# A state-space block with routed experts on one core: mean products moved to GpSimd, exponentials with a ScalarE bias, slot positions kept in PSUM, expert weights unpacked beside the first batch's preparation

## The chip, the cores and the metric

One Trainium2 chip, one of its cores. The metric is the device time of one execution in microseconds, lower is better. The engines are called PE (TensorE), DVE (VectorE), ACT (ScalarE), POOL (GpSimd) and SP (SyncE, which here only issues DMAs).

## The reference, cut to what matters

Two layers follow each other. The first is a Mamba-like block over 16 sequences of 512 tokens with 128 features, 256 inner channels and 16 states:

```
h = layer_norm(x); xs, res = split(h @ in_proj_w)          # 256 + 256 channels
xs = silu(causal_conv4(xs)); delta = softplus(...)
for each state n:  h_n[t] = exp(delta*A_n)[t] * h_n[t-1] + (delta*xs*B_n)[t]
y = sum_n h_n * C_n + xs*D;  x1 = (y * silu(res)) @ out_proj_w + x
```

The second sends each of the 8192 tokens to its 4 best of 16 experts. Their weights come packed as 4-bit codes with one scale for 32 values:

```
xn = layer_norm(x1); logits = xn @ router.T + bias; top 4, probs = softmax(top values)
expert e: glu = clamp(xn @ Wg) * sigmoid(..); y = ((clamp(xn @ Wu) + 1) * glu) @ Wd + bias
out = sum over the 4 experts of probs * y, with layer norm and residual
```

## The kernel before, in words

The program has three phases, each a block in which every engine runs its own list of instructions in order, held together by semaphores.

**Setup** (`setup_phase`). SP loads the packed expert weights first and the block's own weights (counted by `w_in`, 16 DMAs) after them. DVE unpacks the codes in three parts (gate, up, down): eight integer instructions, then two products for each of 4 chunks into `wq`; PE transposes each of the 12 chunks (8 transposes of 128x128) and ACT stores it to `w_all`. Then DVE prepares the block's own weights (`ow`, `wc`, `xpw3`, `dg`). The next phase begins when all of this is done.

**Mamba** (`mamba_phase`). A prologue prepares batch 0: DVE statistics, ACT normalisation, PE projections, ACT evacuations, softplus. Then come 16 batches of 16 slots, slot n being state n. In a slot, DVE does `scan(n)`, the recurrence over 128x1024 elements (L857), then what `light` gives it, then `drive(n+1)`, the product for the next scan (L846), then what `heavy` gives it. ACT makes the decay `dA` three slots ahead. POOL multiplies the state with C (`scaled_state`, L741) into a ring of four, and PE adds it up in PSUM (`gather_state`) three slots later. `scan(n)` may not start before POOL has read `hs` of slot n-4.

In the gaps of batch b the engines also prepare batch b+1 and b+2 (`pre_*`) and finish batch b-1 (`post_*`), each step in a fixed slot. Those on DVE that matter here: `post_y` (gate with silu, reads all of `pY`) in slot 2 ahead of the drive; `post_xn` (m3 = -mean * rstd, 128x4 elements, L888) in slot 9; `post_top` and `post_hot` (the four best and a one-hot table; `dl` = top - max, L920) in slot 13, with `pre_delta` of the next batch behind them; `pre_norm` (mr1 = -mean * rstd, 128x8, L825) in slot 14; `post_sum` in slot 15 ahead of the drive; `post_slots` (hp = hot * pos, 128x256, L952, then its sum, weights and slots) and `post_lo` behind it. ACT's `post_exp` turns `dl` into exponentials.

POOL also scatters the rows of batch b-2 to their experts: 16 indirect DMAs, one in each slot behind `scaled_state`. Before the first one of each of four groups (k) it rewrites ids and weights in the rows and so must wait until the group ahead has landed (`sc_done`). After the last slot POOL writes padding, and scatters the last two batches, 32 DMAs in its own order. The next phase begins when these have landed.

**Experts** (`expert_phase`): 144 tiles of 256 rows, then a combine. The diff doesn't touch it.

Of the kernel before, what the change touches and what calls it, by code (L numbers as in the profile page):

```python
# [24 lines left out]
P = 128  # L25
# [19 lines left out]
def build(nc, x, norm_w, norm_b, in_w, conv_w, conv_b, xp_w, dt_w, dt_b, a_log, d_par, out_w,  # L45
# [5 lines left out]
    with ExitStack() as ctx:  # L51
        def sb(name, shape, dt=F32):
# [24 lines left out]
        setup_phase(nc, keep, g_blk, g_scl, u_blk, u_scl, d_blk, d_scl, g_bias, u_bias, norm_w,  # L77
                    norm_b, in_w, conv_w, conv_b, xp_w, dt_w, dt_b, a_log, d_par, out_w, rt_w,
                    rt_b)
        mamba_phase(nc, keep, x, d_bias, rows_d, x1_d, c_d)  # L80
# [3 lines left out]
def setup_phase(nc, keep, g_blk, g_scl, u_blk, u_scl, d_blk, d_scl, g_bias, u_bias, norm_w,  # L84
                norm_b, in_w, conv_w, conv_b, xp_w, dt_w, dt_b, a_log, d_par, out_w, rt_w, rt_b):
    ident, identb, w_all = keep["ident"], keep["identb"], keep["w_all"]
    with ExitStack() as ctx:
# [3 lines left out]
        def sem(name):  # L91
            return ctx.enter_context(nc.semaphore(name))

        CB = CW // 2
        codes = sb("codes", [P, CHUNKS * CB], U8)
        scl8 = sb("scl8", [P, CHUNKS * 32], U8)
        codes_w, scl_w = codes[:].bitcast(U32), scl8[:].bitcast(U32)
        scl32 = sb("scl32", [P, CHUNKS * 32], I32)
        part = sb("part", [P, 4, CB], U32)
        lo8, hi8 = sb("lo8", [P, CHUNKS * CB], U8), sb("hi8", [P, CHUNKS * CB], U8)  # L100
        wq = sb("wq", [P, 2, CW], BF16)
        ow_sum, ow_done = sb("ow_sum", [P, HALF]), sem("ow_done")
        cw = sb("cw", [P, DI, TAPS])
        wps = [ctx.enter_context(nc.psum_tensor(f"wps{i}", [P, CW], BF16)) for i in range(2)]
        loaded, loaded_g, loaded_u, loaded_d, made, link, quant, turned, stored = (
            sem(n) for n in ("loaded", "loaded_g", "loaded_u", "loaded_d", "made", "link",
                             "quant", "turned", "stored"))
        w_in, a_exp, sel_made = sem("w_in"), sem("a_exp"), sem("sel_made")
        NW = 16
        LOADS = (4, 4, 2)  # L110
# [3 lines left out]
        def _(sp):  # L114
            for m, (blk, scl, done) in enumerate(((g_blk, g_scl, loaded_g),
                                                  (u_blk, u_scl, loaded_u))):
                for h in range(FH):
                    dst = codes_w[:, m * CB:(m + 1) * CB].rearrange(
                        "p (e h c) -> p e h c", e=NE, h=FH)[:, :, h, :]
                    sp.dma_start(dst, blk[:, h * P:(h + 1) * P, :].rearrange("e p c -> p e c")  # L120
                                 ).then_inc(done, 16)
                    dst = scl_w[:, m * 32:(m + 1) * 32].rearrange(
                        "p (e h c) -> p e h c", e=NE, h=FH)[:, :, h, :]
                    sp.dma_start(dst, scl[:, h * P:(h + 1) * P, :].rearrange("e p c -> p e c"),
                                 allow_slow_non_contiguous=True).then_inc(done, 16)
            sp.dma_start(codes_w[:, 2 * CB:].rearrange("p (e c) -> p e c", e=NE),
                         d_blk.rearrange("e p c -> p e c")).then_inc(loaded_d, 16)
            sp.dma_start(scl_w[:, 64:].rearrange("p (e c) -> p e c", e=NE),
                         d_scl.rearrange("e p c -> p e c")).then_inc(loaded_d, 16)
            for dst, src in ((keep["bg"], g_bias), (keep["bu"], u_bias)):  # L130
                for h in range(FH):
                    sp.dma_start(dst[:].rearrange("p (e h) -> p e h", h=FH)[:, :, h:h + 1],
                                 src[:, h * P:(h + 1) * P].rearrange("e (p o) -> p e o", o=1),
                                 allow_slow_non_contiguous=True).then_inc(loaded, 16)

# [17 lines left out]
            sp.wait_ge(loaded, 4 * 16)  # L153
# [47 lines left out]
        def _(dve):  # L201
            words = [loaded_g, loaded_u, loaded_d]
            W = 4 * CB // 4
            steps = 0

            def step(ins):
                ins.then_inc(link, 1)

            for m in range(3):


                dve.wait_ge(words[m], 16 * LOADS[m])
                w = codes_w[:, m * W:(m + 1) * W]
                lo, hi = (t[:].bitcast(U32)[:, m * W:(m + 1) * W] for t in (lo8, hi8))
                if m:
                    dve.wait_ge(link, steps)
                tmp = [part[:, i, 0:W] for i in range(4)]
                step(nc.vector.tensor_scalar(tmp[0], w, 0x07070707, 2, ALU.bitwise_and,
                                             ALU.logical_shift_left))
                step(nc.vector.tensor_scalar(tmp[1], w, 0x08080808, 4, ALU.bitwise_and,  # L220
                                             ALU.logical_shift_left))
                step(nc.vector.tensor_scalar(tmp[2], w, 2, 0x1c1c1c1c, ALU.logical_shift_right,
                                             ALU.bitwise_and))
                step(nc.vector.tensor_scalar(tmp[3], w, 0x80808080, None, ALU.bitwise_and))

                sc = scl32[:, m * 128:(m + 1) * 128]
                step(nc.vector.tensor_copy(sc, scl8[:, m * 128:(m + 1) * 128]))
                dve.wait_ge(link, steps + 4)
                step(nc.vector.tensor_tensor(lo, tmp[0], tmp[1], ALU.bitwise_or))
                step(nc.vector.tensor_tensor(hi, tmp[2], tmp[3], ALU.bitwise_or))  # L230
                dve.wait_ge(link, steps + 5)
                step(nc.vector.tensor_scalar(sc, sc, 23, None, ALU.logical_shift_left))
                steps += 8
                dve.wait_ge(link, steps)
                for c in range(4 * m, 4 * m + 4):
                    u = c % 2
                    if c >= 2:
                        dve.wait_ge(turned, c - 1)
                    pair = wq[:, u, :].rearrange("p (b k t) -> p b k t", k=16, t=2)
                    scale = scl32[:, c * 32:(c + 1) * 32].bitcast(F32).rearrange(  # L240
                        "p (b o) -> p b o", o=1).to_broadcast([P, 32, 16])
                    for t, src in enumerate((lo8, hi8)):
                        last = nc.vector.tensor_tensor(
                            pair[:, :, :, t],
                            src[:, c * CB:(c + 1) * CB].bitcast(F8).rearrange(
                                "p (b k) -> p b k", k=16), scale, ALU.mult)
                    last.then_inc(quant, 1)
# [32 lines left out]
        def _(pe):  # L280
            pe.wait_ge(made, 3)
            for c in range(CHUNKS):
                u = c % 2
                pe.wait_ge(quant, c + 1)
                if c >= 2:
                    pe.wait_ge(stored, c - 1)
# [15 lines left out]
def mamba_phase(nc, keep, x, d_bias, rows_d, x1_d, c_d):  # L302
# [10 lines left out]
    with ExitStack() as ctx:  # L313
# [194 lines left out]
        def _(act):  # L508
# [210 lines left out]
            for n in range(AHEAD):  # L719
                decay(0, 0, n)  # L720
# [1001 lines left out]
```

## Time and profile before

| | |
|---|---|
| time before, median of 3 (range) | 1887.13 us (1885.18 to 1892.24) |
| the profiled execution, its own time | 1888.46 us |
| its span, first to last instruction | 1886.6 us |
| mean granted clock of PE | 0.898 of full speed |
| busy share of the span, from the page | DVE 85%, PE 78%, POOL 64%, ACT 53% |

The profile page gives each engine's busy time over the span; the trace gives every instruction with its start, its duration, and what ended the idle time ahead of it. A row of a timeline reads: start in us, duration in us, engine, line, operation, tile written and tiles read, shapes, count. An instruction that waits inside the engine for something that is no semaphore shows a long duration, not idle time.

### The profile page before, as it was taken

Reading aid. Unit: us, or ns where it says so; the run is one execution under the profiler, and the core shown is the slowest. Engines: PE = TensorE matmul, PEld = TensorE weight load, DVE = VectorE, ACT = ScalarE, POOL = GpSimd, SP = SyncE. Lnnn points to the kernel's source line nnn. Section 1 sums busy time; section 2 is a strip of 40 time slices with the busy share of each in tenths; the row PEclk is TensorE's granted clock in tenths of the full one; section 3 lists DMA queues with packets and bytes.
Section 4 is the critical chain, followed back from the end, with each engine's and each line's share of the span. In section 5 each row is a group of like instructions: output and inputs, shape, how many; then the busy total and the mean of one; then the engine's idle time right before and its main releaser. Section 6 shows DMA issues by size and latency. Waiting matters only on the chain. (4 is left out here: it accounts for less than half of the span.)

```text
span 1886.6 us, 27151 instructions
## 1 busy us (share of the span) xinstructions
PE 1469.5 (78%) x6976; PEld 839.7 (45%) x6976; DVE 1598.2 (85%) x2487; ACT 1001.3 (53%) x1795; POOL 1205.3 (64%) x979
## 2 busy tenths in 40 slices
PE   2687887787877978778787788765059999999967
PEld 2233333333332333333333333322049998999932
DVE  6299999999999999999999999998537777777747
ACT  3565564654645546455465654542136666676611
POOL 2065577676776767667776677776647766677720
PEclk8799898888988989888898888989579999999989
DMA  5112122221222222222122222221323443444468
GB/s 56 62 68 84 55 100 74 100 81 70 100 82 93 78 70 102 74 97 80 70 102 76 97 78 77 89 91 49 115 81 115 119 116 113 119 119 119 123 216 296
DMA packets 138864, 184.25 MB, mean 98 GB/s; under 512 B 47152, under 2 KB 113468, under 8 KB 130432
## 3 DMA queue, kind: packets, MB, share of 16 engines
q1 hardware_dynamic: 108768, 136.10, 23.0%
q0 software_dynamic: 21504, 42.26, 6.5%
q10 hardware_dynamic: 8448, 4.20, 0.7%
q8 instruction: 63, 1.03, 0.2%
q14 instruction: 81, 0.66, 0.1%
HBM read 127.98 MB, written 56.59 MB: 98 GB/s over the span
## 5 line engine op out<-in xcount | busy, mean ns | idle before, releaser
L741 POOL TENSOR_TENSOR hc<-hs_wd,cs_bd 128x1024 f32<-128x1024 f32 x256 | 603.5, 2358 | 269.3 <-DVE hs_wd L857 259.5
L857 DVE TENSOR_TENSOR_SCAN hs_wd<-dA,pD 128x1024 f32<-128x1024 f32 x256 | 584.7, 2284 | 6.8
L1161 PE MATMUL pY<-hc,ident 128*128 128x512 f32 x1024 | 560.4, 670 | 2.8 <-POOL hc L741 2.8
L1372 POOL DMA_INDIRECT expert_out<-yo,xr x288 | 289.2, 1004 | 128.9 <-issue 95.0
L846 DVE TENSOR_TENSOR pD<-du,pB 128x1024 f32<-128x1024 f32 x256 | 313.2, 1224 | 17.5
L769 POOL DMA_INDIRECT expert_rows<-rows,slu x256 | 269.4, 1052 | 85.3 <-issue 44.5
L616 ACT ACTIVATE dA<-delta,a_neg 128x512 f32<-128x512 f32 x256 | 183.2, 716 | 240.0 <-DVE hs_wd L857 139.7
L1161 PEld LDWEIGHTS pY<-hc,ident 128*128 128x128 f32 x1024 | 214.8, 214 | 204.8 <-issue 192.9
L1152 PE MATMUL pB<-bcs,sel 96*128 96x512 bf16 x256 | 107.6, 421 | 244.2 <-DVE pD L846 243.6
L1433 DVE TENSOR_SCALAR ut<-pU,bu 128x256 f32<-128x256 f32 x288 | 126.5, 479 | 128.2 <-PE pU L1501 127.9
L1152 PEld LDWEIGHTS pB<-bcs,sel 96*128 96x128 bf16 x256 | 25.5, 100 | 377.8 <-DVE pD L846 338.9
L619 ACT ACTIVATE dA<-delta,a_neg 128x511 f32<-128x511 f32 x256 | 180.8, 706 | 0.0
L1517 PE MATMUL pO<-hs_wd,it 128*128 x1152 | 175.4, 288 | 0.0
L1517 PEld LDWEIGHTS pO<-hs_wd,it 128*128 128x128 f32 x1152 | 151.8, 192 | 3.3
L1386 ACT ACTIVATE xT<-pX 128x768 bf16<-128x768 bf16 x144 | 116.8, 811 | 57.6 <-PE pX L1482 57.6
L1103 PE MATMUL pP<-hT,wc 128*128 128x512 f32 x256 | 128.7, 628 | 1.6 <-ACT hT L547 0.9
L1403 ACT ACTIVATE sg<-pG,bg 128x256 f32<-128x256 f32 x288 | 121.1, 471 | 7.6 <-PE pG L1501 6.4
L1501 PE MATMUL pG<-xT,w_all 128*128 128x256 bf16 x864 | 119.2, 275 | 4.0 <-issue 1.8
L1482 PE MATMUL pX<-identb,xr 128*128 128x128 bf16 x864 | 72.7, 221 | 62.5 <-DMA xr<-expert_rows 62.5
L1501 PE MATMUL pU<-xT,w_all 128*128 128x256 bf16 x864 | 118.5, 274 | 0.0
L1394 ACT ACTIVATE yo<-pO,xr 128x128 f32<-128x128 f32 x144 | 52.9, 368 | 118.8 <-PE pO L1517 118.8
L1446 DVE SCALAR_TENSOR_TENSOR it<-ut,sg 128x512 f32<-128x512 f32 x144 | 99.8, 693 | 5.0
(189 smaller groups left out, 1962.2 us busy)
## 6 DMA issues: line engine op xcount, KB each, us to landing
cs_bd<-c_rows SPq DMA_DIRECT2D x64, 1024.0 KB, 4.8
xr<-expert_rows SPq DMA_DIRECT2D x144, 194.0 KB
yk<-expert_out SPq DMA_DIRECT2D x16, 1024.0 KB, 8.0
expert_out<-yo,xr POOLq DMA_INDIRECT x288
xa<-in_L_attn_x_dram SPq DMA_DIRECT2D x16, 256.0 KB, 2.7
xb<-in_L_attn_x_dram SPq DMA_DIRECT2D x16, 256.0 KB, 3.2
x_mid<-x1s SPq DMA_DIRECT2D x16, 256.0 KB, 2.3
expert_rows<-rows,slu POOLq DMA_INDIRECT x256, 2.5
```

Of the source, the lines that this page charges most:

```text
L616: nc.scalar.activation(buf[:, 0:L], delta[:, p, 0:L], ACT.Exp, scale=a_neg[:, 0, n:n + 1])
L619: nc.scalar.activation(buf[:, L + 1:], delta[:, p, L + 1:], ACT.Exp, scale=a_neg[:, 1, n:n + 1]).then_inc(S["da_ready"], 1)
L741: nc.gpsimd.tensor_tensor(hc[:, n % RING].rearrange("p (h l) -> p h l", h=HALF), hs[:, n % RING].rearrange("p (h l) -> p h l", h=HALF), cs ...
L769: nc.gpsimd.indirect_dma_start(rows_d, bass.IndirectOffsetOnAxis(ap=slu[:, p, c:c + 1], axis=0), words[:, j, :], None).then_inc(S["sc_done ...
L846: nc.vector.tensor_tensor(pD[:].rearrange("p (h l) -> p h l", h=HALF), du[:, p], pB[n % 2][:].rearrange("p (o l) -> p o l", o=1).to_broadc ...
L857: nc.vector.tensor_tensor_scan(hs[:, n % RING], dA[:, n % RING], pD[:], 0.0, ALU.mult, ALU.add).then_inc(S["h_done"], 1)
L1103: last = mm(pP[:], wc[:, k, h * P:(h + 1) * P], hT[:, k:k + L], start=(k == 0), stop=(k == TAPS - 1))
L1152: mm(pB[n % 2][:], sel[:, n, :], bcs[:, p], start=True, stop=True).then_inc(S["b_ps"], 1)
L1161: last = mm(pY[:, h * L:(h + 1) * L], ident[:], hc[:, n % RING, h * L:(h + 1) * L], start=(n == 0), stop=(n == NS - 1))
L1372: nc.gpsimd.indirect_dma_start(yk_d, bass.IndirectOffsetOnAxis(ap=ids[:, u, sx, ID:ID + 1], axis=0), yo[:, u % 4, sx, :], None, bounds_che ...
L1501: last = mm(ps[q][:, h * TILE:(h + 1) * TILE], w_all[:, bass.ds(m * 4 * CW + (e * FH + h) * P, P)], xT[:, u % 4, part * TILE:(part + 1) * ...
L1517: last = mm(dst, it[:, q, h * TILE + sx * P:h * TILE + (sx + 1) * P], wd32[:, bass.ds((e * FH + h) * DM, DM)], start=False, stop=(h == FH ...
```

## The change

Four edits, all in the first two phases.

1. **Mean products on POOL.** `pre_norm` and `post_xn` leave DVE. POOL makes each as two instructions (`pre_shift` in slot 11, `post_shift` in slot 8, the latter waiting for ACT's `xr_ready`), and for the last batch `post_shift(NB - 1)` stands ahead of the padding and of the last scatters. The scatters are re-spread: in a group of four slots POOL issues 2, 1, 1 and 0 of them.
2. **Exponentials with ACT's bias.** `dl` goes; ACT negates the maximum and runs four exponentials with it as bias.
3. **Slot positions in PSUM.** `pos` is written to a free part of `pQ`; `hp` and its sum `slf` move ahead of the drive of slot 15. `post_y` moves behind the drive of slot 2.
4. **Unpacking in the Mamba phase.** The packed weights are loaded at the start of the Mamba phase; DVE unpacks them between the statistics of batch 0 and of batch 1; PE's transposes and ACT's stores of chunks 0 to 11 stand in slots 6 (two), 8 (two), 10 (two) and 12 (six) of the preparation of batch 0. The buffers borrow `hs`, `hc` and `pD`, so POOL's first `scaled_state` waits for the last transpose and DVE's first drive for the last store.

```diff
+        UNPACKED = {6: (0, 1), 8: (2, 3), 10: (4, 5), 12: range(6, CHUNKS)}
 ...
             def post_exp(b):
-                act.wait_ge(S["d_ready"], b + 1)
-                nc.scalar.activation(ex[:], dl[:], ACT.Exp).then_inc(S["ex_ready"], 1)
+                act.wait_ge(S["top_ready"], b + 1)
+                nc.scalar.activation(nmax[:], top[:, :, 0], ACT.Copy, scale=-1.0
+                                     ).then_inc(S["nm_ready"], 1)
+                act.wait_ge(S["nm_ready"], b + 1)
+                for j in range(JT):
+                    last = nc.scalar.activation(ex[:, j], top[:, j, 0:TOPK], ACT.Exp,
+                                                bias=nmax[:, j:j + 1])
+                last.then_inc(S["ex_ready"], 1)
 ...
+            def pre_shift(b, p):
+                pool.wait_ge(S["r12_ready"], b + 1)
+                nc.gpsimd.tensor_tensor(mr1[:, p], mv[...mean...], rr1[:, p], ALU.mult)
+                pool.wait_ge(S["shift"], b + 1)
+                nc.gpsimd.tensor_scalar(mr1[:, p], mr1[:, p], -1.0, None, ALU.mult
+                                        ).then_inc(S["m12_ready"], 1)
+            def post_shift(b):            # the same for m3, waits for xr_ready
 ...
             def batch(b, p):                                   # POOL
                 for n in range(NS):
                     scaled_state(b, n)
+                    if n == 8 and not early(b, 1):
+                        post_shift(b - 1)
+                    if n == 11 and not late(b, 2):
+                        pre_shift(b + 2, p)
                     if not early(b, 2):
-                        scatter(b - 2, p, n // JT, n % JT)
+                        k, j = n // JT, n % JT
+                        if j == 0:
+                            scatter(b - 2, p, k, 0)
+                            scatter(b - 2, p, k, 1)
+                        elif j < JT - 1:
+                            scatter(b - 2, p, k, j + 1)
 ...
+            pre_shift(0, 0)
+            pre_shift(1, 1)
+            pool.wait_ge(S["turned"], CHUNKS)
             schedule(pool, batch)
+            post_shift(NB - 1)
             pool.wait_ge(S["silu_ready"], NB)
             nc.gpsimd.memset(pad, 0.0).then_inc(S["pad_made"], 1)
 ...
             def light(b, p, n):                                # DVE
-                    if n == 2:
-                        post_y(b - 1, 1 - p)
 ...
             def heavy(b, p, n):
-                    if n == 9:
-                        post_xn(b - 1)
+                    if n == 2:
+                        post_y(b - 1, 1 - p)
 ...
-                if n == 14 and not late(b, 2):
-                    pre_norm(b + 2, p)
 ...
             pre_stats(0, 0)
-            pre_norm(0, 0)
+            unpack()
+            (the two bias instructions of the expert weights)
             pre_stats(1, 1)
-            pre_norm(1, 1)
             pre_delta(0, 0)
+            dve.wait_ge(S["stored"], CHUNKS)
             drive(0, 0, 0)
             schedule(dve, batch)
```

## Rows read from the trace of the kernel before

**Rows 1.** Windows: length, busy PE PEld DVE ACT POOL (count), PEclk, DMA, GB/s.
```profile
0.00:39.20 39.20, 11.97 (x96) 8.92 (x96) 31.09 (x64) 13.58 (x14) 11.64 (x24) 0.88 0.59 54
39.20:86.26 47.06, 24.10 (x44) 8.76 (x44) 6.51 (x21) 23.32 (x37) 0.23 (x3) 0.72 0.17 53
86.26:1308.00 1221.74, 962.08 (x2632) 416.63 (x2632) 1163.66 (x1402) 663.42 (x1121) 860.11 (x607) 0.90 0.24 82
1308.00:1387.66 79.66, 6.82 (x45) 5.18 (x44) 32.45 (x72) 10.03 (x14) 44.11 (x58) 0.56 0.29 99
```

**Rows 2.** Groups by line, DVE, the 16 batches: busy us, mean ns | idle before.
```profile
L857 DVE TENSOR_TENSOR_SCAN hs_wd<-dA,pD 128x1024 f32<-128x1024 f32 x256 | 584.7, 2284 | 6.8
L846 DVE TENSOR_TENSOR pD<-du,pB 128x1024 f32<-128x1024 f32 x256 | 313.2, 1224 | 17.5
L888 DVE SCALAR_TENSOR_TENSOR m<-mv,rr 128x4 f32<-128x4 f32 x15 | 24.7, 1646 | 0.0
L920 DVE TENSOR_TENSOR dl<-top 128x16 f32<-128x16 f32 x15 | 24.3, 1623 | 0.0
L952 DVE TENSOR_TENSOR hp<-hot,pos 128x256 f32<-128x256 f32 x15 | 19.0, 1270 | 0.0
L825 DVE SCALAR_TENSOR_TENSOR mr<-mv,rr 128x8 f32<-128x8 f32 x14 | 16.3, 1161 | 0.0
```

**Rows 3.** Timeline of one batch, slot 9: POOL and DVE.
```profile
573.64 2.36 POOL L741 TENSOR_TENSOR hc<-hs_wd,cs_bd 128x1024 f32<-128x1024 f32 x1
573.87 2.16 DVE L888 SCALAR_TENSOR_TENSOR m<-mv,rr 128x4 f32<-128x4 f32 x1
```

**Rows 4.** The same batch, slot 13.
```profile
591.73 2.71 DVE L920 TENSOR_TENSOR dl<-top 128x16 f32<-128x16 f32 x1
592.04 2.36 POOL L741 TENSOR_TENSOR hc<-hs_wd,cs_bd 128x1024 f32<-128x1024 f32 x1
```

**Rows 5.** Waits of DVE in the 16 batches: total us, times, longest.
```profile
DVE y L864 <- PE pY L1161: 18.7, 10, 2.9
```

**Rows 6.** The next batch, slots 0 to 2: PE and DVE.
```profile
613.27 3.16 PE L1161 MATMUL pY<-hc,ident 128*128 128x512 f32 x4
618.62 1.88 PE L1161 MATMUL pY<-hc,ident 128*128 128x512 f32 x4
620.54 1.22 DVE L864 TENSOR_TENSOR y<-xsr,pY 128x1024 f32<-128x1024 f32 x1 [1.58 <-PE pY L1161]
```

**Rows 7.** Groups by line, POOL, the 16 batches.
```profile
L759 POOL TENSOR_SCALAR rows<-rows 128x4 uint32<-128x4 uint32 x42 | 10.2, 243 | 67.1 <-DMA expert_rows<-rows,slu 67.1
```

**Rows 8.** Timeline of setup and prologue.
```profile
18.38 1.37 SPq L137 DMA_DIRECT2D wx<-in_L_attn_in_proj_w_dram  x1
26.55 1.09 SPq L137 DMA_DIRECT2D rtb<-n_L_ffn_router_bias_dram  x1
26.77 0.41 DVE L218 TENSOR_SCALAR part<-codes 128x512 uint32<-128x512 uint32 x1
29.69 0.73 DVE L243 TENSOR_TENSOR wq<-lo,scl 128x512 bf16<-128x512 fp8e4 x1
34.77 0.42 DVE L254 TENSOR_REDUCE ow_sum<-ow 128x2 f32<-128x256 f32 x1
77.34 1.02 PE L1128 MATMUL pP<-dr,dtw 128*128 128x512 f32 x2
```

**Rows 9.** Behind the last slot: scatters of batch 14 and 15, `xr_ready` between.
```profile
1309.83 1.04 POOL L769 DMA_INDIRECT expert_rows<-rows,slu  x1 [0.82 <-POOL rows L761]
1317.59 0.20 ACT L627 ACTIVATE rr<-lnv 128x4 f32<-128x4 f32 x1
1352.96 0.98 POOL L769 DMA_INDIRECT expert_rows<-rows,slu  x1 [0.82 <-POOL rows L761]
1380.13 0.96 POOL L769 DMA_INDIRECT expert_rows<-rows,slu  x1 [0.30 <-issue]
```

**Rows 10.** The same stretch: `hp` while POOL runs only scatters.
```profile
1327.33 0.42 DVE L952 TENSOR_TENSOR hp<-hot,pos 128x256 f32<-128x256 f32 x1
```

More of the change, by code:

```diff
@@ L92, in sem @@
             return ctx.enter_context(nc.semaphore(name))
[L94 to L101, printed above, removed]
-        ow_sum, ow_done = sb("ow_sum", [P, HALF]), sem("ow_done")
[L103 to L108, printed above, removed]
+        cw = sb("cw", [P, DI, TAPS])
+        ow_sum, ow_done = sb("ow_sum", [P, HALF]), sem("ow_done")
+        made, w_in, a_exp, sel_made = (sem(n) for n in ("made", "w_in", "a_exp", "sel_made"))
         NW = 16
-        LOADS = (4, 4, 2)
         block = ctx.enter_context(nc.Block())
@@ L201, in _ @@
         def _(dve):
[L202 to L247, printed above, removed]
@@ L404, in mamba_phase @@
         pP, pQ = bank("pP"), bank("pQ")
-        names = """w_pool xa_in xb_in x1_ready x1_out
+        g_blk, g_scl, u_blk, u_scl, d_blk, d_scl, g_bias, u_bias = moe
+        CB = CW // 2
+        raw = keep["hs_wd"][:]
+        codes_w = raw.bitcast(U32)[:, 0:1536]
+        scl_w, scl8 = raw.bitcast(U32)[:, 1536:1632], raw.bitcast(U8)[:, 6144:6528]
+        scl32 = raw.bitcast(I32)[:, 1632:2016]
+        part = raw.bitcast(U32)[:, 2016:4064].rearrange("p (i c) -> p i c", i=4)
+        raw = hc[:].rearrange("p r l -> p (r l)")
+        lo8, hi8 = raw.bitcast(U8)[:, 0:6144], raw.bitcast(U8)[:, 6144:12288]
+        wq = raw.bitcast(BF16)[:, 6144:8192].rearrange("p (u c) -> p u c", u=2)
+        wps = [pD[:, i * L:(i + 1) * L].bitcast(BF16) for i in range(2)]
+        w_all = keep["w_all"]
+        LOADS = (4, 4, 2)
+        UNPACKED = {6: (0, 1), 8: (2, 3), 10: (4, 5), 12: range(6, CHUNKS)}
+        names = """loaded loaded_g loaded_u loaded_d link quant turned stored w_pool xa_in xb_in x1_ready x1_out
             pre var_ready r1_ready r12_ready m12_ready h_ready hT_ps hT_ready xs_ps xs_ready res_ps
@@ L717, in _ @@
                 pre(0, 0, slot)
-                norm(1, 1, slot)
+                for c in UNPACKED.get(slot, ()):
+                    store_weights(c)
+            pre_r1(1, 1)
             for n in range(AHEAD):
                 decay(0, 0, n)
+            pre_norm(1, 1)
             schedule(act, batch)
@@ L1265, in batch, with turn_weights @@
                     second_of(b, p, n, pre, post)
+            def turn_weights(c):
+                u = c % 2
+                pe.wait_ge(S["quant"], c + 1)
+                if c >= 2:
+                    pe.wait_ge(S["stored"], c - 1)
+                for t in range(CW // P):
+                    last = nc.tensor.transpose(wps[u][:, t * P:(t + 1) * P],
+                                               wq[:, u, t * P:(t + 1) * P], identb[:])
+                last.then_inc(S["turned"], 1)
             pe.wait_ge(S["w_pool"], 3)
@@ L1270, in _ @@
                 second_of(-1, 1, slot, True, False)
+                for c in UNPACKED.get(slot, ()):
+                    turn_weights(c)
             spread_b(0, 0, 0)
```

204 lines of the change are left out of this document (117 added, 87 removed).

## The prediction, made blind

> **What bounds the kernel now.** I read the page's first part first: DVE is busy for 85% of the span, more than any other engine. But that mixes three phases, so the windows come next [rows 1]. They part the span into setup (39.2 us), the prologue of the Mamba phase up to the first scan (47.1), the 16 batches (1221.7), what follows them up to the first expert tile (79.7), and the experts (the remaining 498), which the diff leaves alone. In the batches DVE is busy 1163.7 of 1221.7 us, 95%, with PE at 79%, POOL at 70% and ACT at 54%: there a microsecond taken from DVE is a microsecond of time, as long as nothing else takes its place. In the prologue no engine is busy for more than half: it is a chain from engine to engine. Behind the batches DVE ends early and POOL's 32 scatters set the end.
>
> The groups by line say what DVE does in the batches [rows 2]. Scan and drive are 898 us and their durations are their sizes. The reader should stop at the small ones: a product of 128x4 elements takes 1646 ns on average, one of 128x16 takes 1623, one of 128x8 1161, while the 128x256 product takes 420 ns where POOL runs nothing but scatters [rows 10]. The timeline shows why [rows 3]: POOL's product over 128x1024 elements ran from 573.64 to 576.00, DVE's tiny `m` was issued at 573.87 and ended at 576.03. In slot 13 the same [rows 4]: `dl` ends at 594.44, POOL's product at 594.40. A DVE instruction that reads two tiles of SBUF stands still until POOL's instruction is over. The drive (second input in PSUM) and the scan (likewise) keep 1224 and 2284 ns throughout [rows 2], so an input in PSUM escapes it. The Trainium skill says this too (SBUF — State Buffer, Who interferes with whom: whichever of the two starts first holds a shared pair of ports and the other fully blocks). The trace agrees.
>
> The last item is `y`: 18.7 us of idle time for PE, 10 times in 15 batches, 2.9 at most [rows 5]. In the example PE ran its four `gather_state` matmuls at 3.16 us instead of 1.88, mostly on the lower of its two clock levels (1.2 GHz), fell behind, and DVE stood idle for 1.58 us [rows 6].
>
> **The change part by part,** against the profiled execution's own 1888.5 us (span 1886.6 and 1.9 around it).
>
> *m3 off DVE.* 15 in the batches, 24.7 us [rows 2]. Behind it stands a scan, which POOL doesn't hold up, so the wait goes and isn't handed on. Issue overlaps: an instruction in between costs its duration less about 0.2 us, so 24.7 - 15 x 0.2 = **-21.7**. POOL pays twice about 0.25 us and a link between them, some 0.7 (nearest row: 243 ns for 128x4 [rows 7]).
>
> *mr1 off DVE.* 14, 16.3 us; behind it too stands a scan. 16.3 - 14 x 0.2 = **-13.5**.
>
> *dl off DVE.* Its 24.3 us look like the largest gain, and I give it almost nothing. What holds it is POOL's product of slot 13, and behind `dl` stand further two-tile products (`hot`, `rest`, `delta`, `du`). I laid POOL's queue out from slot 8 on with the new order: 2.3 us for a product, 1.2 for one more scatter, 2.3 for the rewriting and first scatter of a group, 0.7 for each mean product. It reaches the product of slot 13 about 3.1 us after the scan of that slot ended (2.9 in the batch of [rows 4]). DVE wants `hot` 2.65 us after that scan (1.5 for the light part, 1.15 for the drive); `hot` slips in ahead, and `rest` waits about 1.9 us instead. Only the instruction itself goes: 15 x 0.16, and I write **-1** since the collision may be somewhat longer. Bounds: +8 (each collision a full 2.36 us) to -24 (none).
>
> *pos in PSUM, hp ahead of the drive.* `hp` (19.0 us for 15) has then an input in PSUM and is not held; I take the 0.42 of [rows 10] plus 0.05 for PSUM (the drive, an input in PSUM, shows no more than its elements). 19.0 - 15 x 0.47 = 12.0, less 0.1 each for the new link to `slf`: **-10.5**. `wts`, now the first two-tile product behind the drive, comes 2.2 us or more after the scan, when POOL's 2.36 us are nearly over. Bounds: 0 (wts inherits it all) to -12.
>
> *post_y behind the drive.* Each of the 10 waits is covered for one drive, 1.23 us: **-12.3**, 6.4 remain. Bounds: 0 to -18.7.
>
> *Exponentials on ACT.* Five short instructions for one, about +1 us in slot 14, where DVE asks for the result more than 4 us later. Nothing; without this cover it would be 15.
>
> *What is queued behind POOL's new waits.* `post_shift` waits for `xr_ready`, which in the example comes inside POOL's product of slot 8. Behind it stand the scatters and the next products, for which `scan(n+4)` and PE wait. A lag of 3 us is far from the 10 or so after which the ring of four is empty. The group waits of 67.1 us for landings [rows 7] go, since the free fourth slot covers them, but POOL's idle time was worth nothing. DVE now comes to `post_top` about 2 us earlier against PE and ACT, which had some 3 us in hand: **+2** for waits on `lg`, bounds 0 to +15.
>
> *Setup and prologue.* Setup keeps its 16 DMAs, issued in 27.6 - 18.4 = 9.3 us, plus some 2.5 to land, and DVE's last part, 34.8 to 39.0 [rows 8]: 16.6 instead of 39.2, -22.6. The prologue becomes longer: 0.6 for the mean product on POOL in two steps; two transposes and stores ahead of the silu, 2.6; two transposes of chunks ahead of B and C, 2.5 with the store. So `dt` (ended at 78.4 [rows 8]) ends at 61.5. From there the unpacking sets the pace, since DVE may fill chunk 7 only when PE, behind `dt`, has turned chunk 5: 2.1 for two turns, 1.4 for a chunk, 2.9 for the integer part (26.77 to 29.69 [rows 8]), four chunks in 5.0 (29.69 to some 34.7): 11.4. Then bias, statistics of batch 1, `delta`, `du`, the drive: 5.5. That is 17 instead of 7.9: +9. First scan at 78.7 instead of 86.3: **-7.5**, bounds -12 (PE on its upper level through the chain, at a granted 0.72 now [rows 1]) to -2.
>
> *Behind the batches.* POOL began its scatters at 1309.8; it now waits for `xr_ready` at 1317.8 [rows 9], then makes m3 and the padding: the first scatter 11 us later. Some of it comes back: the 16 scatters of batch 14, amid DVE's and SP's work, took 43 us until the first of batch 15, whose own 16 took 28 [rows 9]; a start 11 us later misses part of that work. **+7**, bounds +3 to +12.
>
> Sum: -21.7 - 13.5 - 1 - 10.5 - 12.3 + 2 - 7.5 + 7 = -57.5, 1888.5 - 57.5 = **1831 us**. The profiled execution lies 1.3 us above the median of the runs shown, within their spread, so I don't shift it.
>
> **The rivals.** *A, the forecast,* 1812 to 1848, chance 0.64. *B, the collisions are handed on*: POOL, later by the mean products and double scatters, holds up more two-tile products in slots 13 and 15, and `lg` comes late. Slots 13 and 15 then give +8 and 0 instead of -11.5, lg +10: 1831 + 28 = 1859. For it: they stand in one queue; against: slot 15 has 2.2 us of cover. 0.17. *C, the new order also frees slot 13* and PE, idle for shorter stretches, keeps its upper level so that all of `y`'s wait goes: -20 and -6, 1805. Against it: the lag worked out above. 0.10. *D, ScalarE or POOL becomes the limit, so that the change doesn't do what it says*: waiting for `xr_ready` behind the silu and its table loads, POOL lags beyond its ring; each further us costs 15. At some 4 us per batch the gain is gone: 1885. 0.03. *F, the mean products win nothing*: if a small POOL product held DVE as long as `m` was held, scans would start no earlier, and the sum loses 21.7 + 13.5: 1866. Against it: `m` was held for what remained of a 2.36 us product [rows 3], and the small ones last about 0.25. 0.02. The Trainium skill leans to this side (Perfetto Trace Analysis, Optimizing Scalar/DVE Operations: moving work between the two might not help, as they share a read port). *E, the other side: PE's clock.* PE is busy 962 of 1222 us at a granted 0.90 [rows 1]. If the denser program is granted less, PE's busy time grows as the inverse; at 0.70 it is 1237 us and longer than the whole stretch is now. With nothing gained there, and setup and tail cancelling, that is 1903. It decides below about 0.75 (962 x 0.90 / 0.75 = 1154, about the forecast's own length of the batches). For it: `gather_state` at 3.16 [rows 6]; against: PE's work stays the same and its load only grows from 79 to 83%. 0.04.
>
> **How the numbers follow.** The range runs from C's figure to B's, 1806 to 1860, and holds all of A and most of B and C. A measurement of this kernel tells about 0.5% (9.4 us) from no change: faster 0.93 (A, B, C, F), same 0.03 (D), slower 0.04 (E).
>
> **What would show it.** No L888 or L825 on DVE; scans still 2284 ns; `hp` near 0.47 us; a long `rest`, `hot` or `du` in slot 13 in most batches (wrong if none: then C); `y` idle near 6 us; the batches 1221.7 - 57 = 1165 us; first scan near 79; first expert tile's transpose 7 us later against the last scan. A scan waiting for POOL would mean D, a granted clock under 0.8 E.

## The result, and the profile after

The changed kernel takes 1823.99 us (median of 4 runs, 1823.29 to 1826.46) against 1889.68 us (1885.18 to 1896.12) for the kernel before on the same chip: a ratio of 0.9652, 95% interval 0.962 to 0.9685. The forecast was 1831 with a range of 1806 to 1860. The total lies 7 us from it, but several of its terms were further off, and their errors cancel in part.

The windows of the changed kernel, over setup, prologue, batches, what follows them, and experts (columns as in [rows 1]):

```profile
0.00:15.60 15.60, 0.00 (x0) 0.00 (x0) 4.12 (x14) 1.51 (x2) 10.71 (x24) 1.00 0.38 80
15.60:74.74 59.14, 33.03 (x140) 16.24 (x140) 29.91 (x70) 33.34 (x46) 1.86 (x7) 0.86 0.40 51
74.74:1236.00 1161.26, 939.94 (x2628) 407.27 (x2628) 1119.28 (x1357) 672.71 (x1185) 865.11 (x664) 0.91 0.25 87
1236.00:1325.00 89.00, 8.44 (x49) 5.87 (x49) 33.29 (x73) 10.66 (x18) 43.69 (x60) 0.55 0.27 88
```

Against [rows 1] the first scan starts at 74.74 instead of 86.26 (-11.5). From the first scan to the start of the last it takes 1156.5 us instead of 1215.4 (-58.8), and from there to the first expert transpose 93.7 instead of 86.9 (+6.9). The experts are as before (497.4 against 498.1). DVE is still the bound of the batches, busy for 96% of them.

The groups by line of DVE in the batches (busy us, mean ns | idle before), which answer to [rows 2] and, for `y`, to [rows 5]:

```profile
L832 DVE TENSOR_TENSOR_SCAN hs_wd<-dA,pD 128x1024 f32<-128x1024 f32 x256 | 584.8, 2284 | 7.3
L821 DVE TENSOR_TENSOR pD<-du,pB 128x1024 f32<-128x1024 f32 x255 | 312.0, 1224 | 21.2 <-DVE hs_wd L832 2.8
L891 DVE CAST topf<-topi 128x16 f32<-128x16 uint32 x15 | 21.3, 1418 | 0.0
L863 DVE TENSOR_TENSOR rest<-xn,rows 128x512 f32<-128x512 f32 x15 | 18.7, 1246 | 0.0
L810 DVE TENSOR_TENSOR du<-delta,xsr 128x1024 f32<-128x1024 f32 x15 | 18.4, 1225 | 0.5
L839 DVE TENSOR_TENSOR y<-xsr,pY 128x1024 f32<-128x1024 f32 x15 | 18.2, 1214 | 0.0
L894 DVE TENSOR_TENSOR hot<-iota_e,topf 128x256 f32<-128x256 f32 x15 | 17.3, 1156 | 0.5
L918 DVE TENSOR_TENSOR hp<-hot,pQ 128x256 f32<-128x256 f32 x14 | 5.8, 411 | 0.0
L931 DVE TENSOR_TENSOR wts<-ex,rc 128x16 f32<-128x16 f32 x14 | 2.3, 161 | 0.0
```

`m`, `mr` and `dl` are gone, scan and drive are what they were, `hp` has its free length and `y` waits for nothing. But look at slot 13. `topf`, a conversion of 128x16 elements that took 162 ns each before (2.4 us for 15), now takes 1418; `hot` was 6.8 us and is 17.3; `rest` was 12.6 and is 18.7. The timeline of one batch shows the hold, DVE's rows among POOL's:

```profile
637.12 0.96 POOL L737 DMA_INDIRECT expert_rows<-rows,slu  x1 [0.30 <-issue]
637.44 3.07 DVE L891 CAST topf<-topi 128x16 f32<-128x16 uint32 x1
638.11 2.36 POOL L687 TENSOR_TENSOR hc<-hs_wd,cs_bd 128x1024 f32<-128x1024 f32 x1
640.54 0.42 DVE L894 TENSOR_TENSOR hot<-iota_e,topf 128x256 f32<-128x256 f32 x1
```

`topf` ends at 640.51, POOL's product at 640.47. Of the 15 batches `topf` is held in 7 (six times for 3.05 to 3.07 us), `hot` in 4 (3.12 to 3.23) and `rest` in 4 (2.67 to 2.88): one of the three in each batch. By the Trainium skill (SBUF — State Buffer, Who interferes with whom) whichever of the two engines issues first holds the shared pair of ports and the other fully blocks, and the same section counts a cast, though it has one input, among the VectorE instructions that can take that pair. The trace agrees that a cast is blocked (3.07 us against 0.17). The order doesn't come out by the two instructions alone: `topf` was issued 0.67 us ahead of the product and was blocked all the same, but 0.32 us behind the start of the scatter's issue (more on this in the last section).

Prologue and tail of the changed kernel, from the timeline:

```profile
64.52 5.04 DVE L978 TENSOR_TENSOR hc<-hc,hs_wd 128x512 bf16<-128x512 fp8e4 x8
70.93 1.20 DVE L807 SCALAR_TENSOR_TENSOR delta<-zt,az 128x1024 f32<-128x1024 f32 x1
1247.59 0.20 POOL L707 TENSOR_TENSOR m<-mv,rr 128x4 f32<-128x4 f32 x1 [11.62 <-ACT rr L559]
1250.46 1.06 POOL L737 DMA_INDIRECT expert_rows<-rows,slu  x1 [0.82 <-POOL rows L729]
1325.00 0.82 PE L1506 MATMUL pX<-identb,xr 128*128 128x128 bf16 x6 [67.82 <-DMA xr<-expert_rows]
```

The unpacking on DVE is the last long thing ahead of `delta`, and behind the last slot POOL stands 11.62 us for ACT's inverse root before any of the last 32 scatters goes out, as against [rows 9].

### The profile page after: what moved, and what is told of

It reads as the page before. It is cut to its first block and busy times, and to the rows that moved or that the text cites. A ratio compares the mean times of both kernels' runs of the same rounds, so it can differ in the third digit from the quotient of the medians.

```text
span 1822.4 us, 27326 instructions
## 1 busy us (share of the span) xinstructions
PE 1445.5 (79%) x6976; PEld 829.4 (46%) x6976; DVE 1550.2 (85%) x2439; ACT 1009.1 (55%) x1859; POOL 1209.1 (66%) x1043
## 3 DMA queue, kind: packets, MB, share of 16 engines
q1 hardware_dynamic: 108768, 136.10, 23.7%
## 5 line engine op out<-in xcount | busy, mean ns | idle before, releaser
L1173 PE MATMUL pY<-hc,ident 128*128 128x512 f32 x1024 | 545.4, 654 | 4.1 <-POOL hc L687 3.2
L1173 PEld LDWEIGHTS pY<-hc,ident 128*128 128x128 f32 x1024 | 209.5, 209 | 200.6 <-issue 186.0
```

The lines of the kernel that those rows point to most:

```text
L1173: last = mm(pY[:, h * L:(h + 1) * L], ident[:], hc[:, n % RING, h * L:(h + 1) * L], start=(n == 0), stop=(n == NS - 1))
```

## The experiments

Twelve kernels; each has the edit named and is otherwise the changed kernel (1824) unless it says so. Seven undo or vary a part of the change, one moves `y` in the kernel before, and four follow what these showed. Ratios are to the kernel before, run on the same chip.

**Mean products back on DVE.**

```diff
-                    if n == 8 and not early(b, 1):
-                        post_shift(b - 1)
-                    if n == 11 and not late(b, 2):
-                        pre_shift(b + 2, p)
+                    elif n == 9:          # VectorE, behind the drive
+                        post_xn(b - 1)
+                if n == 14 and not late(b, 2):
+                    pre_norm(b + 2, p)
 ...                                   # the same ahead of batch 0 and behind the last slot
```

> The changed kernel with both mean products back on DVE (slots 9 and 14, one instruction each), the new spread of the scatters kept. Theory (the wait for POOL's long product sat on these two and went with them): L m3 about 1.6 us and mr1 about 1.2 us again, the batches 30 to 35 us longer than in the changed kernel; behind the batches POOL no longer waits for the last mean product, 7 us shorter. Together about 1824 + 33 - 7 = 1850 us. Rival F (the products win nothing by moving): batches unchanged, about 1817.

Measured: 1848.94 us (1846.49 to 1850.17), ratio 0.9764 [0.9727, 0.9801]. The groups of DVE in its batches:

```profile
L896 DVE CAST topf<-topi 128x16 f32<-128x16 uint32 x15 | 29.7, 1978 | 0.0
L863 DVE SCALAR_TENSOR_TENSOR m<-mv,rr 128x4 f32<-128x4 f32 x15 | 28.9, 1927 | 0.0
L800 DVE SCALAR_TENSOR_TENSOR mr<-mv,rr 128x8 f32<-128x8 f32 x14 | 16.7, 1193 | 0.0
```

The stretch from first to last scan grows by 30.5 us, the tail returns to 86.9. The move is worth 25 us in all: rival F falls. In the batches it is worth 30.5, less than the 35.2 of the forecast, although `m` and `mr` take 45.6 us here against 41.0 in the kernel before. One difference is in slot 13: with `m` and `mr` on DVE, `topf`, `hot` and `rest` take 49.0 us (29.7, 9.1, 10.2) and in the changed kernel 57.3. So with the means on POOL slot 13 is 8 us longer.

**`y` back ahead of the drive of slot 2.**

```diff
             def light(b, p, n):
+                    if n == 2:
+                        post_y(b - 1, 1 - p)
...
             def heavy(b, p, n):
-                    if n == 2:
-                        post_y(b - 1, 1 - p)
```

> The changed kernel with post_y ahead of the drive of slot 2 again. Theory: idle time ahead of y returns, 12 to 19 us in all, about 1836 to 1843 us. Rival (PE is simply no longer late, because it idles less and keeps its clock): y's idle stays under 5 us even there, 1824 to 1829.

Measured: 1823.98 us (1822.41 to 1827.66), ratio 0.9642 [0.9605, 0.968]. The theory fell: without the cover of the drive `y` waits for 0.4 us in all 15 batches together. The batch with the longest of these waits, and PE's granted clock in its slot 1 (the column behind POOL's, 0.94):

```profile
578.38 3.62 PE L1173 MATMUL pY<-hc,ident 128*128 128x512 f32 x4
586.58 1.88 PE L1173 MATMUL pY<-hc,ident 128*128 128x512 f32 x4
588.50 1.22 DVE L839 TENSOR_TENSOR y<-xsr,pY 128x1024 f32<-128x1024 f32 x1 [0.25 <-PE pY L1173]
582.31:585.97 3.66, 3.66 (x12) 1.86 (x10) 3.52 (x3) 3.08 (x5) 2.54 (x5) 0.94 0.00 0
```

PE still runs one gather mostly at its lower level of 1.2 GHz (3.62 us), but one slot earlier than in [rows 6], so that it has caught up when `y` wants the last one. The same slot 1 in the batch of [rows 6]:

```profile
613.02:616.67 3.65, 3.63 (x6) 1.71 (x7) 3.51 (x2) 1.33 (x2) 2.80 (x5) 0.60 0.00 0
```

That holds for every batch. In the kernel before, PE's granted clock over slot 1 is 0.50 to 0.60 in the ten batches in which `y` waits, and 1.00 in the five in which it doesn't. Here it is 0.94 to 1.00 in all 15 and in the changed kernel 0.92 to 1.00; there its low stretches lie in slots 14, 15 and 0. So the wait goes with the place of PE's slow stretch.

**The same move in the kernel before.**

```diff
             def light(b, p, n):
-                    if n == 2:
-                        post_y(b - 1, 1 - p)
...
             def heavy(b, p, n):
+                    if n == 2:
+                        post_y(b - 1, 1 - p)
```

> One edit to the kernel before: only the drain product y of slot 2 goes behind that slot's drive and scan, as in the change. Theory, from moving it back in the changed kernel at no cost: the 18.7 us for which VectorE waited for y's gather are a property of the old slots 14 and 15, whose long VectorE work let TensorE idle and fall to its lower clock; here that work is still there, so the move takes the wait away: 1890 - 12 to - 19, 1871 to 1878. Rival: the move is worth nothing here too (a wait of the same length turns up ahead of slot 3's drive): 1886 to 1894.

Measured: 1879.40 us (1876.75 to 1886.17), ratio 0.9934 [0.9904, 0.9965], 14 us less than 1893.6. In the groups the 16th `y`, behind the last slot, is counted too (0.5 of the 4.3 us of wait):

```profile
L864 DVE TENSOR_TENSOR y<-xsr,pY 128x1024 f32<-128x1024 f32 x16 | 19.5, 1219 | 4.3 <-PE pY L1161 4.1
```

So the term of the forecast (-12.3, with 6.4 of wait left) is about right for the surroundings it was read in: 3.8 us of wait are left in the batches, 14.9 are gone. In the changed kernel the wait is gone twice over: some other part removes it too. Which one wasn't isolated. The mean products alone can't be it, since the first experiment has them back and `y`, there behind the drive, waits 0.5 us in its batches, less than the 3.8 here. Two of the later experiments point to what DVE does in slot 15 behind its drive, where `hp` stood before.

**pos in SBUF, `hp` still ahead of the drive.**

```diff
-                pos = pQ[:, 2 * JT * NE:3 * JT * NE].rearrange("p (j e) -> p j e", e=NE)
+                pos = pos_sb[:]
```

> The changed kernel with pos in an SBUF tile instead of PSUM, hp still ahead of the drive of slot 15. Theory (two SBUF inputs stand still for POOL's product, an input in PSUM escapes): hp meets the product of slot 15 about 0.4 us after that began and waits 1.9 us each time, hp mean 2.3 us, 15 x 1.9 = 28 us, about 1850. Rival (the earlier place alone made hp short): hp 0.41 us, 1824.

Measured: 1847.59 us (1845.74 to 1852.5), ratio 0.9769 [0.973, 0.9808].

```profile
L919 DVE TENSOR_TENSOR hp<-hot,pos_sb 128x256 f32<-128x256 f32 x15 | 36.0, 2399 | 0.0
L864 DVE TENSOR_TENSOR rest<-xn,rows 128x512 f32<-128x512 f32 x15 | 32.5, 2166 | 0.0
```

An input in PSUM is worth 24 us here, twice what the forecast gave it, because `hp` ahead of the drive is held for 1.99 us without it, not for the 0.85 of [rows 2]. And the hold that `topf` had in slot 13 has moved to `rest`, which is now held in 10 batches; `hot` is held in 4 as before, `topf` takes 246 ns. Changing the length of one slot shifts DVE against POOL in others. `y`, behind its drive here, waits for nothing in the batches, although `hp` is long: a long slot 15 ahead of the drive doesn't bring its wait back.

**`dl` and the single exponential back.**

```diff
+                nc.vector.tensor_tensor(dl[:], top[:, :, 0:TOPK],
+                                        top[:, :, 0:1].to_broadcast([P, JT, TOPK]), ALU.subtract
-                for j in range(JT): activation(ex[:, j], top[:, j, 0:TOPK], ACT.Exp, bias=...)
+                nc.scalar.activation(ex[:], dl[:], ACT.Exp)
```

> The changed kernel with dl and the single exponential back. Theory (one collision with POOL in slot 13 whichever DVE instruction it hits): dl takes the wait from topf, hot and rest, whose excess falls from 36 us to under 12, and the whole becomes 0 to 5 us longer: 1824 to 1829. Rival (dl's 24.3 us were its own and are gone): about 1848.

Measured: 1829.74 us (1827.29 to 1834.97), ratio 0.9676 [0.9637, 0.9714].

```profile
L857 DVE TENSOR_TENSOR rest<-xn,rows 128x512 f32<-128x512 f32 x16 | 21.2, 1324 | 4.2 <-ACT rows L571 4.2
L884 DVE TENSOR_TENSOR dl<-top 128x16 f32<-128x16 f32 x16 | 15.6, 974 | 0.0
L891 DVE TENSOR_TENSOR hot<-iota_e,topf 128x256 f32<-128x256 f32 x16 | 15.4, 966 | 0.6
L888 DVE CAST topf<-topi 128x16 f32<-128x16 uint32 x16 | 8.5, 529 | 0.0
```

One instruction more takes part in the hold, and the hold is shared out among four instead of three. In the two profiles first to last scan are 1156.3 and 1156.5 us; of the 5.7 us by which the median is longer, 3.3 are in the profile's tail (97.0 against 93.7). The theory's size fell: `topf`, `hot` and `rest` are still held for some 25 us over their free times, not for under 12. But the rival would have needed 24 us, and the batches lose none: removing `dl` wins nothing in them, although it takes 15.6 us here.

**The unpacking back in setup.**

```diff
+    setup_phase(nc, keep, g_blk, g_scl, u_blk, u_scl, d_blk, d_scl, g_bias, u_bias, ...)
-            unpack()                       # and turn_weights on PE, store_weights on ScalarE
```

> One part of the change undone: the expert weights are unpacked in the setup again, with nothing of the first batch's preparation beside it; all else as in the changed kernel. Theory: this part alone made the first scan start 11.5 us earlier (86.3 before, 74.7 after), and the batches behind it don't see it: first scan at about 86, the stretch from first to last scan 1156 as in the changed kernel, 1824 + 11.5 = 1835.5, 1832 to 1839. Rival: part of the 11.5 us is of the removed mean products and of the later preparation of batch 1, so less comes back: 1828 to 1831.

Measured: 1835.33 us (1834.39 to 1838.17), ratio 0.9694 [0.9662, 0.9727]; first scan at 87.17, first to last 1158.0. This part alone is worth 11.3 us, and the batches don't see it.

**The scatters in their old spread.**

```diff
-                        if j == 0: scatter(.., 0); scatter(.., 1)
-                        elif j < JT - 1: scatter(.., j + 1)
+                        scatter(b - 2, p, n // JT, n % JT)
```

> One edit of the change undone: GpSimd's scatters go back to one in each slot (the change issues two, one, one, none in each four slots). Theory: which instruction of slot 13 is held goes by GpSimd's place in that slot, so this kernel shows the holds of slot 13 shared out otherwise among topf, hot and rest, with a sum within 10 us of the 38 of the changed kernel: 1814 to 1834. Rival: the new spread is worth something by itself, since with four scatters each four slots, one of them in slot 11 beside the new mean product and one in slot 15, GpSimd falls behind and its state scalings hold up the drives or scans of slots 12 to 15: over 1840.

Measured: 1824.92 us (1821.52 to 1827.73), ratio 0.9627 [0.9591, 0.9663]: no difference. Its groups in the batches:

```profile
L802 DVE SCALAR_TENSOR_TENSOR delta<-zt,az 128x1024 f32<-128x1024 f32 x15 | 21.9, 1462 | 0.0
L858 DVE TENSOR_TENSOR rest<-xn,rows 128x512 f32<-128x512 f32 x15 | 20.5, 1365 | 0.0
L805 DVE TENSOR_TENSOR du<-delta,xsr 128x1024 f32<-128x1024 f32 x15 | 20.4, 1361 | 0.5
L886 DVE CAST topf<-topi 128x16 f32<-128x16 uint32 x15 | 16.2, 1078 | 0.0
```

About the same total of hold, 39 us over the free lengths against 38, now falls on six instructions (`topf`, `hot`, `rest`, `delta`, `du`, and `slu` of slot 15).

**The last mean product alone back on DVE.**

```diff
-            post_shift(NB - 1)             # GpSimd, ahead of the padding and the last scatters
+            post_xn(NB - 1)                # VectorE, behind post_x1(NB - 1, 1)
```

> One edit to the changed kernel: only behind the last slot, the last batch's mean product goes back to VectorE (0.20 us there) and leaves GpSimd's queue, so that the scatters of batch 14 no longer stand behind a wait for ScalarE's inverse root. Theory: the tail's growth of 6.9 us (last scan to first expert transpose 86.9 before, 93.7 after) is all this wait, so the tail returns to about 87 and the time is 1824 - 7 = 1817. Rival: the tail's length is set by the 32 scatters' own issue on GpSimd and the chain of batch 15, so that they only start earlier and end as late: 1824, tail 93 to 94.

Measured: 1816.88 us (1815.57 to 1819.39), ratio 0.9591 [0.9563, 0.9618]. The tail is 1229.0 to 1315.3, 86.3 us. POOL's first scatter of batch 14 comes 6.9 us behind the start of the last scan instead of 19.2 (1235.91 and 1250.46). Of these 12.3 us 7 arrive at the end, and they are the whole growth of the tail.

**The scatter groups one slot later.** POOL's own order ahead of slot 13 becomes shorter.

```diff
-                    if not early(b, 2):
-                        k, j = n // JT, n % JT
+                    if not early(b, 2) and n > 0:
+                        k, j = (n - 1) // JT, (n - 1) % JT
```

> One edit to the changed kernel: GpSimd's groups of scatters start one slot later (none in slot 0, the last two in slots 14 and 15), so that it stands at the same place of its own order about a microsecond earlier when VectorE reaches its slot 13. Theory: the hold of 1.7 to 3.1 us that exactly one of topf, hot and rest meets in slot 13 of nearly every batch (38 us over their free times in all) is a matter of when GpSimd's scaling of that slot runs; moved, the hold is gone or falls where VectorE has a one-input scan: 1824 - 30 to - 38, about 1790. Rival: some other small VectorE instruction of slots 13 to 15 (du, hp, slu, wts) takes the same hold instead, 1820 to 1826. Second rival: the late end of the scatters holds up the slot words of the next batch: over 1830.

Measured: 1797.34 us (1794.3 to 1800.16), ratio 0.9482 [0.9446, 0.9518], 26.7 us below the changed kernel. First the timeline of the batch shown above, then the groups:

```profile
622.75 4.67 POOL L687 TENSOR_TENSOR hc<-hs_wd,cs_bd 128x1024 f32<-128x1024 f32 x2
626.99 0.47 DVE L891 CAST topf<-topi 128x16 f32<-128x16 uint32 x1
627.50 0.43 DVE L894 TENSOR_TENSOR hot<-iota_e,topf 128x256 f32<-128x256 f32 x1
628.45 0.68 DVE L863 TENSOR_TENSOR rest<-xn,rows 128x512 f32<-128x512 f32 x1
...
L891 DVE CAST topf<-topi 128x16 f32<-128x16 uint32 x16 | 13.4, 840 | 0.0
L863 DVE TENSOR_TENSOR rest<-xn,rows 128x512 f32<-128x512 f32 x15 | 10.2, 681 | 0.0
L894 DVE TENSOR_TENSOR hot<-iota_e,topf 128x256 f32<-128x256 f32 x16 | 6.8, 425 | 0.6
```

POOL's product of that slot now ends at 627.42, 0.43 us behind the issue of `topf`, and no scatter stands ahead of it. Over 15 batches the three take 29.9 us instead of 57.3; first to last scan shrinks by 26.2. Nothing else takes the hold over. So the hold of slot 13 is a matter of when POOL's product runs, and it can be moved to where DVE doesn't mind. PE's granted clock in the batches rises too, from 0.91 to 0.95, but that isn't what wins: DVE waited for PE nowhere in the changed kernel's batches for more than some tenths of a microsecond in all, and the shorter `topf`, `hot` and `rest` account for the gain.

**Both edits.** Their diffs together.

> Both of the last two edits on the changed kernel. They lie in different places (behind the last slot; in slot 13 of each batch), so by the theory their gains add: 1817 + 1790 - 1824 = about 1783. By the two rivals together it is 1824.

Measured: 1790.28 us (1787.98 to 1794.46), ratio 0.9453 [0.9424, 0.9481]. The gains add (1797.3 - 7.1 = 1790.2). This version beats both kernels.

**The groups two slots later, on top of both edits.**

```diff
+                    if not early(b, 2) and n > 1:
+                        k, j = (n - 2) // JT, (n - 2) % JT
...
+                            if n == NS - 1:
+                                scatter(b - 2, p, k, j + 2)
```

> On the kernel with both edits (last mean product on VectorE, scatter groups one slot later; 1790): the groups start two slots later, with three scatters left for slots 14 and 15 together with the group's metadata. Theory: topf still keeps 0.64 us of hold each (12.8 us for 16 instructions of 0.16), because GpSimd's scaling ends that much behind topf's start; a slot with less ahead of it lets it end sooner, so up to 10 us go: 1780 to 1785. Rival: GpSimd then has two scatters in slot 15 and lags into slot 0 and 1 of the next batch, where the 1024-wide products and the drain stand: no gain or a loss, 1788 to 1800.

Measured: 1861.05 us (1859.96 to 1864.5), ratio 0.9831 [0.9806, 0.9856]. Both the theory and the size of the rival fell: 71 us are lost.

```profile
651.51 1.02 POOL L737 DMA_INDIRECT expert_rows<-rows,slu  x1 [0.17 <-issue]
652.02 2.93 DVE L897 CAST topf<-topi 128x16 f32<-128x16 uint32 x1
652.55 2.36 POOL L687 TENSOR_TENSOR hc<-hs_wd,cs_bd 128x1024 f32<-128x1024 f32 x1
...
L897 DVE CAST topf<-topi 128x16 f32<-128x16 uint32 x15 | 40.6, 2710 | 0.0
L936 DVE CAST slu<-slf 128x16 uint32<-128x16 f32 x15 | 33.1, 2206 | 0.1
L840 DVE TENSOR_TENSOR y<-xsr,pY 128x1024 f32<-128x1024 f32 x16 | 19.5, 1220 | 14.0 <-PE pY L1180 13.9
```

First to last scan grows by 66.4 us against the kernel with both edits (1195.2 against 1128.8). Counted over that stretch, `topf` grows by 28.1, `slu` by 29.5 and the wait ahead of `y` by 7.8, from 0.2 to 8.0; the other 6.0 of the 14.0 in the row stand ahead of the 16th `y`, behind the last slot. The scatter now stands right ahead of the product of the slot in which DVE reaches `topf`, and another in slot 15 ahead of the one that meets `slu`. The wait of `y` is back in six batches (1.24 to 1.32 us each) although it stands behind the drive, and in these six PE's granted clock over slot 1 is 0.50. Here it is the part of slot 15 behind its drive that became long (`slu`, 2.2 us each), as it was in the kernel before (`hp` there).

**The norm's mean product one slot later, on top of both edits.**

```diff
-                    if n == 11 and not late(b, 2):
+                    if n == 12 and not late(b, 2):
```

> On the kernel with both edits (1790): GpSimd's mean product of the norm (two small instructions and their link, 0.65 us) goes from behind its scaling of slot 11 to behind that of slot 12. In the kernel with both edits topf (0.16 us free) lasts 0.80 us on average, since GpSimd's scaling of slot 12 ends about 0.5 to 0.6 us behind topf's start. Theory: VectorE's hold ends where GpSimd's product ends, so 0.65 us less ahead of that product takes away all of it: topf 0.16 to 0.2 us, 1790 - 10 = 1780. Rival: one further slot of lag builds up behind (hot, rest, du, slu held as in the kernel with scatters two slots later, where they cost 66 us over the batches), 1795 or more.

Measured: 1792.68 us (1790.03 to 1793.55), ratio 0.9477 [0.9446, 0.9508]: no gain, and the theory falls.

```profile
625.73 2.35 POOL L687 TENSOR_TENSOR hc<-hs_wd,cs_bd 128x1024 f32<-128x1024 f32 x1 [1.09 <-PE pY L1178]
626.75 1.35 DVE L895 CAST topf<-topi 128x16 f32<-128x16 uint32 x1
```

In this batch POOL had been ready a microsecond earlier, and then waited for PE to free a place in the ring. Here its own queue no longer sets when the product starts. The expectation also named the wrong product: in the traces the product that holds `topf` is the one of slot 13, and the mean product still stands ahead of that one. The 15 batches fall into two kinds: in seven, in which POOL waited 0.7 to 1.1 us ahead of the product, `topf` takes 1.25 to 1.65 us, in the other eight 0.17 to 0.66. The kernel with both edits has five of the long kind.

## Why the prediction was right, step by step

The measured sizes for the batches are counted here from each instruction's start to the next one's, less the wait between them, over the stretch from the first to the last scan, so that overlaps drop out and the parts add up.

- *m3 and mr1 off DVE* (-21.7 and -13.5): right in kind. Nothing behind them in their slots was held. The sizes are -23.7 and -15.2, since on average an instruction in between costs its duration less 0.07 to 0.08 us, not less 0.2. Put back they cost 43.5 of their own, but the batches grow by 30.5 only: the hold of slot 13 becomes shorter by 8, and the rest lies in the drives and scans.
- *dl* (-1, bounds +8 and -24): the step "the collision is handed on" is right. Its size was at the bound: `dl`, `topf`, `hot`, `rest`, `delta` and `du` together take 8.1 us more without `dl`. The step that failed is "`hot` slips in ahead". POOL's place was forecast well (its product of slot 13 was to start 3.1 us after that slot's scan, and in the batch shown it starts 3.2 after), but `topf`, with a single input, was given no hold at all, and the scatter's issue ahead of the product wasn't counted as something that holds.
- *pos in PSUM, hp* (-10.5, bounds 0 and -12): mis-sized by a little. `hp` gives -9.8 (0.41 us each against 1.19 in the 14 of the stretch), `wts` -3.2, its sum `slf` -0.7 and `slu` +0.5: -13.2, beyond the bound. `wts` didn't inherit anything; it lost what it had.
- *post_y* (-12.3, bounds 0 and -18.7): all 18.7 went, and not by the step given. In the changed kernel the cover of the drive isn't what removes the wait; the same move in the kernel before is worth 14. What differs is PE's clock in slot 1: 0.50 to 0.60 before in the ten batches with a wait, 0.92 to 1.00 after. This is the part where the forecast's mechanism was wrong.
- *lg* (+2): nothing; DVE's waits there are below 1 us.
- The drives cost 4.9 more, not foreseen: their idle time rose from 17.5 to 21.2, and 1.2 are overlap. Small instructions give -1.0. Together -38.9 + 8.1 - 13.2 - 18.7 + 4.9 - 1.0 = -58.8 for the batches, as measured; the forecast was -57.
- *Setup and prologue* (-7.5, bounds -12 and -2): -11.5. The chain was right, the unpacking the last long thing ahead of `delta`, but everything came sooner: setup took 15.6, not 16.6 (the three parts named for it, 9.3, 2.5 and 4.2, add up to 16.0 only), and `dt` ended at 58.64, not 61.5, with PE at a granted 0.86 over the prologue (0.72 before). A faster PE was the condition named for the lower bound; how much of the 4 us is its clock wasn't isolated.
- *Behind the batches* (+7): +6.9, by the wait named, shown by taking it away.

Against the forecast slot 13 came out 9.1 us worse and the drives 4.9 worse; the mean products 3.7, `hp` 2.7, `y` 6.4, `lg` 2, the small ones 1.0 and the prologue 4 better. With 0.1 behind the batches -57.5 becomes -63.4; with 0.7 in the experts and roundings the spans differ by 64.2. That the total lies within 7 us is in part luck: errors of 14 us in one direction met 20 in the other. Rival B's mechanism happened in slot 13 at its own figure. C's result happened in `y`, though PE didn't keep its upper level: its slow stretch came sooner. D, E and F: no scan waited for POOL, the granted clock was 0.91 in the batches, and F fell to the first experiment.

What stays open is which part of the change moved PE's slow stretch out of slot 1 and with it took away `y`'s wait (`hp` and its sum leaving the place behind the drive of slot 15 fits all the runs, but wasn't undone alone), and what would free the last 0.64 us of hold on each `topf`. In the batches in which it is long, POOL waits for PE or for a landing ahead of its product of slot 13.

## What to carry to other kernels

A VectorE instruction whose mean duration is several times its free one can be a reading about another engine's schedule: before it is moved or removed, ask what stands behind it and whether that could be held as well. If it could, removing it wins only its own free length (`dl`: nothing in the batches); if a scan or a product with an input in PSUM stands behind, the wait goes. The cheapest cure was neither: one slot's shift in GpSimd's order of scatters won 27 us without touching VectorE, and a second slot lost 71, so such a phase is to be measured, not reasoned, and measured again after every other edit. When two edits each cure a wait, undoing one shows nothing; try the edit in the kernel before as well. And an instruction moved to a queue with long work behind it needs its last, unpipelined occurrence checked by itself: here that one cost 7 us.

## What the runs showed of the hardware that I had not expected

A conversion with one input of 128x16 elements is held as a two-input product is: `topf` takes 0.17 us free and 3.07 at most in the changed kernel, `slu` 2.52 in the kernel with the groups two slots later. And the hold begins before POOL's product does. In the changed kernel `topf` was issued 0.67 us ahead of the product, in the other 0.53, both while POOL was issuing a scatter (637.12 to 638.08, 651.51 to 652.53), and both ended with the product behind it. In the kernel with the groups one slot later no scatter stood there, and `topf` was held only for what was left of the product: issued at 626.99, over at 627.46, the product at 627.42.

The issue of a scatter holds such a conversion by itself. The kernel before shows it, just ahead of the slots of [rows 6], and behind the last slot, where POOL runs no products at all:

```profile
608.07 1.01 POOL L769 DMA_INDIRECT expert_rows<-rows,slu  x1 [0.16 <-issue]
608.68 0.37 DVE L968 CAST slu<-slf 128x16 uint32<-128x16 f32 x1
...
1327.40 1.18 POOL L769 DMA_INDIRECT expert_rows<-rows,slu  x1 [0.30 <-issue]
1328.24 0.32 DVE L968 CAST slu<-slf 128x16 uint32<-128x16 f32 x1
```

`slu`, 0.17 us free, ends at 609.05 and 1328.56, the issues at 609.08 and 1328.58. In 12 of the 14 batches between the first and the last scan it was issued 0.61 us into a scatter's issue and took 0.37 to 0.38; in one it came 0.24 us into it and took 0.175. The early part of an issue lets it through: in the batches of the changed kernel `topf` takes 0.17 where it comes up to 0.31 us into the issue, and is held to the end of the product behind it from 0.32 on. Behind the last slot the border lies later: there `slu` came 0.46 us into an issue and took 0.18. The converse shows too: in the kernel with the groups one slot later, 13 scatters are issued while `du`, a product of two tiles in SBUF, runs, and take 1.97 us each instead of about 1.0.
